# Three attentions of a decoder: the probabilities become the stationary operand of the value products

**Profile.** The page is one execution under the profiler, slowest core; times in us unless marked ns, Lnnn a source line. Parts: engine busy times, 40 slices in busy tenths (PEclk is TensorE's granted clock), DMA queues, the critical chain, the costliest instruction groups (busy, mean ns, idle before and its releaser), DMA issues.

```text
span 2222.1 us, 41558 instructions
## 1 busy us (share of the span) xinstructions
PE 1922.5 (87%) x14968; PEld 1472.8 (66%) x14968; DVE 1286.1 (58%) x3282; ACT 871.8 (39%) x1779; POOL 1096.2 (49%) x1664
## 2 busy tenths in 40 slices
PE   5576789898898988989898988989889888989996
PEld 3443467677676676666676666766677666767785
DVE  5254547655666547655576546664567655765552
ACT  2421344334443444344443444434443344433442
POOL 2402363557434564355734575445743566345564
PEclk8576799999898999999999999999999999999998
DMA  6000010001000000000000000000000000000000
GB/s 168 25 0 1 1 26 1 1 1 26 4 2 1 1 26 4 1 3 3 26 1 1 2 26 4 1 1 3 26 4 1 2 1 4 2 1 1 1 3 4
DMA packets 24111, 22.70 MB, mean 10 GB/s; under 512 B 16266, under 2 KB 22132, under 8 KB 23412
## 3 DMA queue, kind: packets, MB, share of 16 engines
q1 hardware_dynamic: 23892, 19.89, 3.3%
HBM read 18.83 MB, written 1.05 MB: 9 GB/s over the span
## 4 chain that ended last, share of the span: by engine, by line
PE 58%; DVE 16%; POOL 11%; issue 9%; ACT 4%; POOLq 0%; DVEq 0%; ACTq 0%
PE ps L941 4%; PE ps L942 4%; PE ps L926 4%; PE ps L943 4%; PE ps L928 4%; POOL xp_l L1406 4%; PE ps L927 4%; PE ps L897 4%; PE ps L1090 3%; POOL pr_l L1406 3%; PE ps L797 2%; DVE smax L1701 2%; PE ps L798 2%; DVE xmax_x L1783 2%; PE ps L892 2%
## 5 line engine op out<-in xcount | busy, mean ns | idle before, releaser
L1406 POOL TENSOR_TENSOR xp_l<-xp 128x512 f16<-128x512 f32 (+1 forms) x672 | 661.9, 988 | 821.0 <-ACT xp L1268 815.5
L1268 ACT ACTIVATE xp<-ps 128x512 f32<-128x512 f32 (+1 forms) x672 | 378.8, 564 | 640.9 <-PE ps L928 640.2
L1783 DVE TENSOR_REDUCE xmax_x<-ps 128x1 f32<-128x512 f32 x576 | 393.3, 688 | 318.8 <-PE ps L897 311.3
L1406 POOL TENSOR_TENSOR pr_l<-pr 128x512 f16<-128x512 f32 (+1 forms) x248 | 249.9, 1030 | 137.3 <-ACT pr L1223 126.1
L941 PE MATMUL ps<-xp,c_tok 128*97 128x256 bf16 (+1 forms) x624 | 179.5, 288 | 14.3 <-ACT xo_x L1278 7.3
L941 PE MATMUL ps<-xp,cx_tok 128*97 128x256 bf16 (+1 forms) x624 | 177.8, 285 | 14.7 <-ACT xo_x L1278 7.6
L942 PE MATMUL ps<-xp,c_tok 128*97 128x256 bf16 (+1 forms) x624 | 177.8, 285 | 0.0
L926 PE MATMUL ps<-xq_h,c_hl 99*128 99x256 f16 (+1 forms) x624 | 176.3, 283 | 0.0
L942 PE MATMUL ps<-xp,cx_tok 128*97 128x256 bf16 (+1 forms) x624 | 175.9, 282 | 0.0
L928 PE MATMUL ps<-xq_h,c_hl 96*128 96x256 f16 (+1 forms) x624 | 175.8, 282 | 0.0
L943 PE MATMUL ps<-xp_l,c_tok 128*97 128x256 f16 (+1 forms) x624 | 175.1, 281 | 0.0
(11 more groups left out here) (362 smaller groups left out, 4327.8 us busy)
## 6 DMA issues: line engine op xcount, KB each, us to landing
ct<-in_ctxT SPq DMA_DIRECT2D x8, 600.4 KB
raw_tok<-in_ctx SPq DMA_DIRECT2D x8, 576.0 KB
c_wg<-in_wg SPq DMA_DIRECT2D x1, 1088.0 KB, 7.8
c_wu<-in_wu SPq DMA_DIRECT2D x1, 1088.0 KB, 9.9
c_wd<-in_wd SPq DMA_DIRECT2D x1, 1088.0 KB, 5.0
xin<-in_x SPq DMA_DIRECT2D x8, 128.0 KB, 2.2
out<-ys SPq DMA_DIRECT2D x8, 128.0 KB, 1.9
c_wd<-in_sel SPq DMA_DIRECT2D x1, 768.0 KB
```

The source lines that it names most:

```text
L1268: fn(xp_slot(i, n)[0:k_, 0:w], bank(first_bank + n % 2, k_, 0, w), ACT.Exp, scale=scale).then_inc(xa_e[i].sem, 1)
L1406: sub = lambda out, a, b_: nc.gpsimd.tensor_tensor(out, a, b_, ALU.subtract)
L1783: red(cross.xmax[:, t, c:c + 1], bank(PART_BANK[q], P, 0, PARTS[c][1]), AX.X, ALU.max).then_inc(xa_xd[1].sem, 1)
```

**Old kernel.**

- median of 3 runs: 2219.15 us (2219.02 to 2220.26)
- the profiled execution's own time: 2223.88 us
- its span, first to last instruction: 2222.1 us
- mean granted TensorE clock: 0.926 of full speed
- busy share of PE, DVE, POOL, ACT: 87%, 58%, 49%, 39%

**Computes.**

```
def _L0_attn_ref(x, Wq, Wk, Wv, Wo):            # 16 heads of 8 channels, rotary, causal
    attn = jax.nn.softmax(scores + mask, axis=-1)
    out = jnp.einsum('bhqk,bhkd->bhqd', attn, v)
    return out.transpose(0, 2, 1, 3).reshape(B, S, D) @ Wo.T
def _L1_attn_ref(...):                          # the same heads, relative positions, causal
    out = jnp.einsum('bhqk,bhkd->bhqd', attn, Vh) + jnp.einsum('bhqk,qkd->bhqd', attn, rel_v)
    return out.transpose(0, 2, 1, 3).reshape(B, S, E) @ W_o + b_o
def _L1_xattn_ref(query, cross, key_padding_mask, ...):   # 12 heads of 64 channels, 1601 keys
    attn = jax.nn.softmax(scores, axis=-1)
    out = jnp.einsum('bhqk,bkhd->bhqd', attn, v).reshape(b, tq, INNER)
    return out @ Wo.T + bo
x = _layernorm(x + _L0_attn_ref(...)); x = _layernorm(x + _L0_xattn_ref(...))
x = _layernorm(x + _L0_ffn_ref(...));  x = _layernorm(x + _L1_attn_ref(...))
x = _layernorm(x + _L1_xattn_ref(...)); x = _layernorm(x + _L1_ffn_ref(...))
```

**Modification.** All value products named above turn round: the probabilities are the stationary operand (128 keys by 128 queries, one tile for each half of the queries), and the values with their column of ones move past them, 97 columns in the cross attention and 9 (8 channels and a one) in a self attention. The result has queries on the rows. The layer-0 cross attention stays as it was.

In a self attention the denominators are now one column per head, so DVE takes one reciprocal of 128 by 32 and one multiplication into `on`; PE transposes `on` (two transposes), ACT copies them to `ot`, and the output product follows. `vm` shrinks to 9 columns per head and needs no zeros around them.

In the cross attention ACT copies the 128 by 194 sums to `oq` (`gathered`), PE transposes them (`turn`) into the half of a score bank that a lone tile leaves free, and ACT copies that to `xo` (`turned`). For this the lone tile of 65 keys moves from step 6 to step 3.

```diff
+SINGLE = 3
+CROSS_TILES = [[(NK - 1, LASTK)] if p == SINGLE else [(2 * (p - (p > SINGLE)) + j, P) for j in range(2)] for p in range(NPAIR)]
...
-        vm = sb("vm", [P, (QT * NH + 1) * P])
+        vm = sb("vm", [P, 2, QT, NH, HD + 1], F16)
...
                     for k, h in enumerate(heads):
-                        o = bank(5, P, (h // HALF) * SEQ + SEQ - n, n)
-                        high, cols = pr_high(g)[:, k * n:(k + 1) * n], slice(k * n, (k + 1) * n)
-                        mm(o, value_of(v_h, kt, h), high, start=(g == 0 and k == 0), stop=False, skip_group_check=True)
-                        mm(o, value_of(v_l, kt, h), high, start=False, stop=False, skip_group_check=True)
-                        m = mm(o, value_of(v_h, kt, h), pr_l[:, g % 4, cols], start=False, stop=(kt == 1), skip_group_check=True)
+                        for t in range(kt, QT):
+                            o, q0 = bank(5, P, (t * NH + h) * (HD + 1), HD + 1), k * n + (t - kt) * P
+                            high, low = pr_high(g)[:, q0:q0 + P], pr_l[:, g % 4, q0:q0 + P]
+                            mm(o, high, v_h[:, kt, h, :], start=(g == 0 and k == 0 and t == 0), stop=False, skip_group_check=True)
+                            mm(o, high, v_l[:, kt, h, :], start=False, stop=False, skip_group_check=True)
+                            m = mm(o, low, v_h[:, kt, h, :], start=False, stop=(kt == 1), skip_group_check=True)
...
-                for _ in range(1 + QUOTIENTS):
+                for _ in range(QUOTIENTS):
                     yield
+                pe.wait_ge(sa_on[i].sem, sa_on[i].at(b, 1))
+                for t in range(QT):
+                    m = nc.tensor.transpose(bank(7, P, t * P, P), on[:, t, :, :].rearrange("p h c -> p (h c)"), ident)
+                m.then_inc(sa_t[i].sem, 1)
+                yield
                 pe.wait_ge(sa_ot[i].sem, sa_ot[i].at(b, 1))
...
-                for j, (kt, k_) in enumerate(pair_tiles(p)):
-                    o = bank(3, DC + 1, 0, SEQ)
-                    mm(o, c.tok_h[0:k_, kt, :], xp_high(n, k_, j * SEQ, SEQ), start=(kt == 0), stop=False, skip_group_check=True)
-                    mm(o, c.tok_l[0:k_, kt, :], xp_high(n, k_, j * SEQ, SEQ), start=False, stop=False, skip_group_check=True)
-                    m = mm(o, c.tok_h[0:k_, kt, :], xp_l[0:k_, n % 3, j * SEQ:(j + 1) * SEQ], start=False, stop=(kt == NK - 1),
-                           skip_group_check=True)
+                for j, (kt, k_) in enumerate(CROSS_TILES[p]):
+                    for t in range(QT):
+                        o, q0 = bank(3, P, t * (DC + 1), DC + 1), j * SEQ + t * P
+                        mm(o, xp_high(n, k_, q0, P), c.tok_h[0:k_, kt, :], start=ends[0] and j == 0 and t == 0, stop=False, skip_group_check=True)
+                        mm(o, xp_high(n, k_, q0, P), c.tok_l[0:k_, kt, :], start=False, stop=False, skip_group_check=True)
+                        m = mm(o, xp_l[0:k_, n % 3, q0:q0 + P], c.tok_h[0:k_, kt, :], start=False, stop=ends[1] and j == 1, skip_group_check=True)
...
+            def turn(b, h, n):
+                pe.wait_ge(xa_oq[1].sem, xa_oq[1].at(b, h + 1))
+                for t in range(QT):
+                    m = nc.tensor.transpose(bank(1 + n % 2, DC + 1, SEQ + t * P, P), oq[:, t * (DC + 1):(t + 1) * (DC + 1)], ident)
+                m.then_inc(xa_s[1].sem if n < TOTAL else last_turn.sem, 1)
...
+            def gathered(b, h):
+                act.wait_ge(xa_pv[1].sem, xa_pv[1].at(b, h + 1))
+                nc.scalar.copy(oq[:], bank(3, P, 0, QT * (DC + 1))).then_inc(xa_oq[1].sem, 1)
...
-                for f in range(2):
-                    m = v.reciprocal(rden[64 * f:64 * f + 64, :], ps[64:128, 5, f * SEQ:(f + 1) * SEQ])
-                    yield
-                step(m)
-                settle()
-                for f in range(2):
-                    m = tt(ot[64 * f:64 * f + 64, :], ps[0:64, 5, f * SEQ:(f + 1) * SEQ], rden[64 * f:64 * f + 64, :], ALU.mult)
-                m.then_inc(sa_ot[i].sem, 1)
+                o = bank(5, P, 0, QT * NH * (HD + 1)).rearrange("p (t h c) -> p t h c", t=QT, h=NH)
+                step(v.reciprocal(rden[:], o[:, :, :, HD]))
+                settle()
+                tt(on[:], o[:, :, :, 0:HD], over(rden[:], HD), ALU.mult).then_inc(sa_on[i].sem, 1)
```

More of the change, by code:

```diff
@@ L138 @@
 PART_BANK = [4, 0, 0, 4, 0, 4]
-STEPS = (74, 83, 208, 30, 21)
+STEPS = (73, 82, 206, 30, 21)
 SLOT = 32
@@ L378, in tiles @@
             return ap.rearrange("p (t n) -> p t n", n=n)
[L381 to L391, removed]
+        v_h, v_l = vm[:, 0, :, :, :], vm[:, 1, :, :, :]
         def xp_slot(i, n):
@@ L474, in decoder_kernel @@
         xa_pv = heads_("xa_pv", 1)
+        xa_oq = heads_("xa_oq", 1)
+        last_turn = count("last_turn")
         xa_o = heads_("xa_o", 1)
@@ L922, in scores @@
                     pe.wait_ge(xa_e[1].sem, xa_e[1].at(b.plus(-1), TOTAL - 1 + n))
-                for j, (kt, k_) in enumerate(pair_tiles(p)):
+                if p == SINGLE + 2 and h > 0:
+                    pe.wait_ge(xa_o[1].sem, xa_o[1].at(b, h))
+                elif p == SINGLE + 2 and not b.known(0):
+                    pe.wait_ge(xa_o[1].sem, xa_o[1].at(b.plus(-1), XH))
+                for j, (kt, k_) in enumerate(CROSS_TILES[p]):
                     o = bank(1 + n % 2, k_, j * SEQ, SEQ)
@@ L1035, in cross_steps @@
                         scores(b, h, p)
+                        if p == SINGLE and h > 0:
+                            turn(b, h - 1, n)
+                        elif p == SINGLE and not b.known(0):
+                            turn(b.plus(-1), XH - 1, n)
                         if joins and p == 4:
@@ L1225, in self_attention @@
                         yield
-                for _ in range(1 + QUOTIENTS):
+                for _ in range(QUOTIENTS):
                     yield
+                act.wait_ge(sa_t[i].sem, sa_t[i].at(b, 1))
+                nc.scalar.copy(ot[:], bank(7, P, 0, SEQ)).then_inc(sa_ot[i].sem, 1)
+                yield
                 yield from normalise(b, 3 * i + 1, front, front.res[0])
@@ L1331, in cross_steps @@
                         if p == 1 and h > 0:
-                            sums(b, 1, h - 1)
+                            gathered(b, h - 1)
                         elif p == 1 and not b.known(0):
-                            sums(b.plus(-1), 1, XH - 1)
+                            gathered(b.plus(-1), XH - 1)
+                        if p == SINGLE and h > 0:
+                            turned(b, h - 1, NPAIR * h + p)
+                        elif p == SINGLE and not b.known(0):
+                            turned(b.plus(-1), XH - 1, NPAIR * h + p)
                         if h == CUT and p == 4 and not b.known(NB - 1):
@@ L1531, in _ @@
             v.memset(g_mat[DC:DC + 1, :, D:D + 1], 1.0)
-            for t in range(QT):
-                for f in range(2):
-                    v.memset(value_slots(v_h, t, f, HALF * HD), 1.0)
+            v.memset(v_h[:, :, :, HD:], 1.0)
             dve.wait_ge(loaded_first, 16 * len(first_loads))
@@ L1743, in self_attention @@
                     yield
-                    step(tt(esum[:], near[:, :, 0, :], near[:, :, 1, :], ALU.add))
+                    tt(wnear[:, :, :, HD], near[:, :, 0, :], near[:, :, 1, :], ALU.add)
+                    yield
+                    yield
                     settle()
-                    for t in range(QT):
-                        yield
-                        tt(wnear[:, t, :, 0, :], prod[:, t, 0, :].rearrange("p (f n) -> p f n", f=2), prod[:, t, 1, :].rearrange("p (f n) -> p f n", f=2), ALU.add)
-                        for f in range(2):
-                            m = v.tensor_copy(wnear[:, t, f, 1, :].rearrange("p (h c) -> p h c", c=HD), over(esum[:, t, f * HALF:(f + 1) * HALF], HD))
+                    m = tt(wnear[:, :, :, 0:HD], *(prod[:, :, a, :].rearrange("p t (h c) -> p t h c", c=HD) for a in range(2)), ALU.add)
                     m.then_inc(sa_w.sem, 1)
```

75 lines of the change are left out of this document (38 added, 37 removed).

**Predicted.** PE was taken to lead the chain of waits, with POOL close behind in the self attentions' value stretches. 31 + 31 + 32 + 3 - 17 = 80 us off 2222.1, corrected to a median of 2139 us; range 2070 to 2212.

**Outcome.** Change in run time: -2.8%.

The changed kernel takes 2158.48 us (median of 4 runs, 2150.84 to 2162.89) against 2219.09 for the kernel before on the same chip (4 runs, 2216.02 to 2220.26): a ratio of 0.972, 95% interval 0.970 to 0.974. 61 us went where 80 were forecast; the time lies inside the range, 19 us above the 2139.

A forecast was written before the change was run, and what follows sets the result against it.

The forecast's parts named there:

- Cross value products: Cross attention: 67 us less for products, 21 more for transposes, PE's net 46, of which 67% arrives: 31 us gained.
- POOL's short subtraction moves from step 6 to 3 and keeps its size: Cross attention: moving the lone tile leaves POOL's short subtraction the same size; no cost counted.
- Clock: Whole kernel: fewer PE columns lower the granted clock; ten more 4 us stretches at 1.7 us each, 17 us lost.
- Quotient: Self attentions: PE's 35.8 us of waiting before the output product go, 3.5 us of transposes come: 32 us gained.
- Self attentions, value products: PE saves 62 us, half arrives: 20 us within POOL's slack, 11 behind the last subtraction, 31 us gained.
- two thirds of that [slack]: Self attention value stretches: two thirds of POOL's 1.4 and 2.4 us slack gained, 2.5 us a batch, 20 us.
- POOL busy over 95%: Sign of a right prediction: POOL busy over 95% in the value stretches.
- Start: Kernel start: the smaller `vm` takes less clearing by DVE, for which PE's first instruction waits: 3 us gained.
- A floor of 58 ns: Rival, chance 0.05: value products with their loads cannot start closer than 58 ns; 8 us gained, 2211 us.
- slow loads of every other half-word: Rival, chance 0.08: loads of one 16-bit value in two are slow; 294 us lost, about 2515 us.
- The others take it up: Rival, chance 0.15: steps waiting for DVE, ACT, POOL stay as long, clock falls more often; 20 us gained, 2199 us.
- PE's share of the chain falls and POOL's rises: Sign of a right prediction: on the chain of waits PE's share gets lower and POOL's higher; no size given.

The follow-up runs named there:

- run 2: Kernel before with only the cross attention part: new value products, turn, lone tile in step 3; self attentions as before. 2224.79 us, ratio 1.001.
- runs 5 and 6: The kernel before, and it with only the cross attention part, both with the same dummy products, most ahead of PE's waits: 2242.46 and 2223.01 us.
- run 9: Kernel before with only the lone tile moved to step 3 of a head, value products as before: 2198.02 us, ratio 0.991.
- run 3: Kernel before with each self attention reciprocal taken over 16 columns in place of 256, numerators mostly not divided: 2183.29 us, ratio 0.984.
- run 1: Changed kernel with the cross attention put back to its old form, so only the self attentions are changed: 2156.44 us, ratio 0.972.
- run 7: Changed kernel with dummy products, most ahead of PE's waits, none ahead of the output product: 2160.54 us, ratio 0.972.
- run 11: Changed kernel with the lone tile and the turn in step 2 in place of step 3: 2194.81 us, ratio 0.989.

**Why the prediction came out as it did.**

**Cross value products, 31 us forecast, nothing arrived.** Its prices were right where PE alone sets the time: 44 ns a product against 47 forecast, 110 for a turn's transpose, 0.74 us saved a head against 0.70 (67 us over 96 heads). At equal clock the part does bring some of its 31: 24 us by the heads of run 2, 19.5 by runs 5 and 6. What failed is that its effect on the clock was no part of this term: the clock was a separate 17 us for the whole change, where the cross part alone has 56 us more at half clock between the outputs, an estimate of 21 us. The step "POOL's short subtraction moves from step 6 to 3 and keeps its size" took the move at nothing; it costs 0.32 us in a head of the last batch, under 4 us in its 12, and nothing that shows in the other batches (run 9).

**Clock, 17 us forecast.** Between first and last output the whole change has 109 us more at half clock, an estimate of 41 us at 0.38. The step that failed is its count: ten more stretches of 4 us at a clock of 0.58 are 34 us at half clock. The sign and the kind of stretch were right, the number was a guess. The sign of a wrong prediction that the text named, a clock under 0.91, did appear (0.906, with the blank counted as full). The 24 us that the term lacks are about the 19 us between forecast and time. The other four terms make 97 us, and what came (61) with this estimate (41) makes 102; that these agree is in part luck, since single terms came out higher and lower.

**Quotient, 32 us forecast.** 36 to 40 us by run 3, and the wait of 35.8 us is 0.9. The reciprocal of 32 columns took 0.36 us (0.3 taken).

**Self attentions, value products, 31 us forecast.** What is left of run 1's 67 us after run 3's 36 to 40 and the start is 23 to 27 us, if the parts add. The products cost 25 ns (30 taken). But 20 of the 31 us were to come inside the value stretches, out of POOL's slack, and there none came. Windows of three value stretches of the changed kernel:

```profile
983.50:999.30 15.80, 14.53 (x258) 10.75 (x256) 3.80 (x10) 9.28 (x19) 15.53 (x16) 1.00 0.01 3
1229.80:1245.60 15.80, 14.53 (x257) 10.74 (x255) 3.80 (x10) 9.28 (x19) 15.56 (x16) 1.00 0.01 2
1419.00:1437.00 18.00, 16.50 (x251) 11.22 (x250) 4.67 (x11) 8.92 (x17) 15.25 (x16) 0.81 0.01 2
```

At full clock a stretch of a layer-0 attention takes 15.8 us, 1.8 less than in the earlier trace rows, and POOL is busy for 98% of it: there POOL is the limit that the text named. The third, of a layer-1 attention, falls to a clock of 0.81 and takes 18.0 us, longer than the 17.2 of before, with POOL at 85%. The first two are the exceptions. From the first subtraction to the last, the 13 attentions behind the first three take 226.5 us together before, with 0.5 us at half clock; 229.2 in the changed kernel, with 83; and 242.9 in run 1, with 70. Only those two of the 13 stay at full clock in the changed kernel, so "POOL busy over 95%" is right for them and wrong for the others (at most 94%). The step that failed is "two thirds of that [slack]": the clock falls there and takes it.

What did come stands outside. From the last subtraction to the last value product 23.9 us over 16 attentions fell to 14.7 (7.5 in run 1), against the 11 forecast. And from each output product to the first subtraction of the next attention run 1 spends 20 us less in all than run 3, with 50 us less at half clock, an estimate of 19 from the clock; the prediction has no term for that.

**Start, 3 us.** PE's first wait falls from 13.3 us to 9.6 in run 1, which has the same clearing of `vm`.

**The rivals.** A floor of 58 ns and slow loads of every other half-word fall with the timeline: 44 and 25 ns, loads of 102 against 101. The Trainium skill's 81 ns for 128 columns ("TensorE: Matmul & The Clock Gate", section "Back-to-back issue gap") is not borne out: products of 128 columns follow at 58 ns, these narrower ones at 44 and 25, and the forecast did well to go by the rows. *The others take it up* was right for the cross part and wrong for the rest; of its two reasons the clock is the one that the heads and runs 5 and 6 bear out. That PE's share of the chain falls and POOL's rises turned out to be no sign of the products at all: run 9, with the products of before, has PE at 43% and POOL at 22% too.

**What stays open.** In the self attentions most of the new half clock stands in the value stretches. Why it falls in one head of the cross stream and not in the next, and why moving one short tile by three steps takes it from 157 to 87 us in one kernel and from 178 to 212 in another, no run here settles. That the heads with more half clock are the longer ones is an agreement over single executions; of the runs in which the clock was raised on purpose, 5 and 6 bear it out, and run 7 could not, since its dummies took 125 us of half clock from the heads and cost as much as they gave. What half clock costs in the first 280 us no run shows.

**What to carry to other kernels.**

What is gained by taking columns off TensorE can be given back by the clock, as here: read the granted clock and the time at half clock of both kernels before explaining a gain that did not come, see from where on the clock is on record, and compare the same stretch at the same clock. Look at all stretches of a kind before taking one as typical, and at the profiled execution's place among the runs. Where TensorE alone sets the time, a short step is worth something only where TensorE does not wait anyway, so ask of a moved step what the engine did at its old and its new place. When the chain of waits shifts to another engine, check with a run that leaves the change out whether the change did it.

**What was not expected of the hardware.**

Products of 9 columns with a 128-column load each follow one another at 25 ns, 12 in 0.3 us, though each load lasts about 100 ns in the rows; those of 97 columns at 44 ns. And the time at half clock is very sensitive: between first and last output it went from 87 to 332 us over kernels with nearly the same work (runs 9 and 11, without dummies), and the place of one short tile and its turn alone made 66 us of half clock and 36 us of time (after and run 11).
